# Heads in pairs on row halves, query copies on ScalarE, and a new order within a body

## The diff under test

Three things are done together. The query and the key of two heads are projected by one matmul each (Wq and Wk apart, head 2a in rows 0 to 63 and head 2a + 1 in rows 64 to 127), and the scores of both heads are made in one step from 64 rows each, neighbouring matmuls on different row halves; their banks are three, and the scan's sums share one bank, so that the scan does all chunks of one half of the channels first and reads each pair of B and C rows twice. The copy of the projections out of PSUM is ScalarE's and no longer VectorE's. The plan is written anew: most steps have ScalarE's copy half a slot behind TensorE's work, the expert mixture, the projections and the scan have other slots, and the output product of the first sequence (z, out) is in the next body, its last matmuls in two steps. The weights' set-up is left out below.

```diff
--- before.py
+++ after.py
@@ -92,7 +92,8 @@
         bdt = sb("bdt", [P, HALF])
         a_neg = sb("a_neg", [P, HALF, NS])
         d_skip = sb("d_skip", [P, HALF])
-        m_qk = sb("m_qk", [P, H, DM])
+        wq_t = sb("wq_t", [P, H // 2, P])
+        wk_t = sb("wk_t", [P, H // 2, P])
         wv_t = sb("wv_t", [P, NE * DH])
         wg_t = sb("wg_t", [P, 2, NE, H])
         wo_t = sb("wo_t", [DH, NE, DM])
...
@@ -186,8 +188,8 @@
         def bank(name):
             return ctx.enter_context(nc.psum_tensor(name, [P, 512], F32))
 
-        Y = [bank("Y0"), bank("Y1")]
-        S = [bank("S0"), bank("S1")]
+        Y = bank("Y")
+        S = [bank("S0"), bank("S1"), bank("S2")]
         Q, PT, O, X = bank("Q"), bank("PT"), bank("O"), bank("X")
 
 
...
@@ -247,76 +249,79 @@
                 for e in ENGINES:
                     PLAN[e].append((at.get(e, time), step))
 
+        def fills(time, *step):
+
+            plan(time, step, scalar=time + 0.5)
+
         plan(0.5, ("M2", "gate"))
         plan(1.0, ("M1", "start"))
         plan(1.5, ("M2", "project"))
         plan(2.0, ("M2", "residual"), sync=2.5)
         plan(3.5, ("M2", "scale"))
-        plan(1.5, ("A2b", "attn", 1))
-        plan(1.0, ("A2b", "face", 1, 3), scalar=1.5)
-        plan(2.0, ("A2b", "store", 1, 3))
-        plan(3.5, ("A2b", "read", 1))
-        for part in range(3):
-            plan(5.0 + 4 * part, ("A2a", "face", 0, part), scalar=5.5 + 4 * part)
-        plan(17.0, ("A2a", "face", 0, 3), scalar=17.5)
-        plan(22.5, ("A2a", "face", 1, 0))
-        plan(25.0, ("A2a", "face", 1, 1), scalar=25.5)
-        plan(29.0, ("A2a", "face", 1, 2))
+        fills(4.5, "M2", "transpose")
+        fills(7.0, "A0", "gates", 0)
+        fills(7.5, "A0", "gates", 1)
+        for j in range(4):
+            fills(8.0 + j, "A0", "values", j)
+            plan(9.0 + j, ("A0", "keep", j))
+        for d, t in enumerate((8.5, 9.5, 11.0, 12.0, 13.0, 13.5, 14.5), 1):
+            plan(t, ("A0", "rank", d))
+        plan(15.0, ("A0", "top2"), scalar=9.0)
+        plan(14.0, ("A0", "refetch"))
+        plan(15.5, ("A0", "turn"))
+        plan(16.0, ("A0", "spread", 0))
+        for rc, (t0, t1) in enumerate(((17.5, 18.5), (20.0, 21.0), (22.5, 23.5), (25.0, 26.0))):
+            fills(t0, "A0", "mix", rc, 0)
+            fills(t1, "A0", "mix", rc, 1)
+            plan(t0 + 1.0, ("A0", "put", rc, 0))
+            plan(t1 + 1.0, ("A0", "put", rc, 1))
+            if rc < 3:
+                plan(t1 + 0.5, ("A0", "spread", rc + 1))
+        plan(28.5, ("A0", "fetch", 0))
         plan(1.0, ("A2a", "fetch", 1))
-        plan(4.5, ("M2", "transpose"), scalar=5.0)
-        plan(4.5, ("A2b", "spread", 1))
+
+        for part, t in enumerate((5.0, 9.0, 14.0, 17.0)):
+            fills(t, "A2a", "face", 0, part)
+            plan(t + 1.0, ("A2a", "store", 0, part))
+        for part, t in enumerate((22.0, 26.5, 30.0)):
+            fills(t, "A2a", "face", 1, part)
+            plan(t + 1.0, ("A2a", "store", 1, part))
+        fills(0.0, "A2b", "face", 1, 3)
+        plan(1.0, ("A2b", "store", 1, 3))
+        plan(18.0, ("A2a", "attn", 0))
+        plan(19.0, ("A2a", "read", 0))
+        plan(27.0, ("A2a", "spread", 0))
+        plan(1.5, ("A2b", "attn", 1), sync=8.0)
+        for j, t in enumerate((0.5, 1.0, 2.5, 3.5)):
+            fills(t, "A2b", "z", 0, j)
+        plan(4.5, ("A2b", "read", 1))
+        plan(4.0, ("A2b", "spread", 1))
+        plan(5.5, ("A2b", "out_first", 0))
+        plan(6.5, ("A2b", "out", 0), vector=7.0, sync=7.5)
         for j in range(4):
-            plan(6.5 + j, ("A2b", "z", 1, j), scalar=7.0 + j)
-        plan(5.0, ("A0", "gates", 0), scalar=5.5)
-        plan(5.5, ("A0", "gates", 1), scalar=6.0)
-        plan(10.5, ("A2b", "out", 1))
-        for d in range(1, NE):
-            plan(6.0 + d / 2, ("A0", "rank", d))
-        plan(10.0, ("A0", "top2"), scalar=7.0)
-        for j in range(4):
-            plan(7.0 + j, ("A0", "values", j), scalar=7.5 + j)
-        plan(11.0, ("A0", "turn"))
-        plan(11.5, ("A0", "spread", 0))
-        for j in range(4):
-            plan(8.0 + j, ("A0", "keep", j))
-        plan(12.0, ("A0", "refetch"))
-        for rc in range(4):
-            t = 13.5 + 2 * rc
-            plan(t, ("A0", "mix", rc, 0), scalar=t + 0.5)
-            plan(t + 1, ("A0", "mix", rc, 1), scalar=t + 1.5)
-            for s in range(2):
-                plan(t + 1 + s, ("A0", "put", rc, s))
-            if rc < 3:
-                plan(t + 1, ("A0", "spread", rc + 1))
-        plan(24.0, ("A0", "fetch", 0))
+            fills(8.5 + j, "A2b", "z", 1, j)
+        plan(12.0, ("A2b", "out_first", 1))
+        plan(13.0, ("A2b", "out", 1), vector=13.5, sync=14.0)
+
         plan(16.0, ("M0", "norm"))
         plan(17.0, ("M0", "scale"))
-        plan(18.5, ("M0", "transpose"), scalar=19.0)
-        plan(18.0, ("A2a", "attn", 0))
-        for part in range(4):
-            plan(6.0 + 4 * part, ("A2a", "store", 0, part))
-        plan(23.5, ("A2a", "store", 1, 0))
-        plan(26.0, ("A2a", "store", 1, 1))
-        plan(29.5, ("A2a", "store", 1, 2))
-        plan(18.5, ("A2a", "read", 0))
-        plan(20.5, ("A2a", "spread", 0))
-        for j in range(4):
-            plan(23.5 + j, ("A2a", "z", 0, j), scalar=24.0 + j)
-            plan(21.0 + j, ("M0", "project", j), vector=21.0 + j)
-        plan(28.0, ("A2a", "out", 0), vector=28.5)
-        plan(22.5, ("M0", "conv", 0), vector=21.5)
-        plan(23.5, ("M0", "silu", 0))
-        plan(25.0, ("M0", "conv", 1), vector=24.5)
+        fills(18.0, "M0", "transpose")
+        for j, t in enumerate((19.0, 20.5, 21.5, 23.0)):
+            plan(t, ("M0", "project", j), scalar=t + 0.5, vector=t + 0.5)
+        plan(21.0, ("M0", "conv", 0), scalar=22.5)
+        plan(23.0, ("M0", "silu", 0))
+        plan(24.0, ("M0", "conv", 1), scalar=25.0)
         plan(26.0, ("M0", "silu", 1))
-        plan(27.5, ("M0", "xdbl"))
-        plan(28.5, ("M0", "dt", 0))
-        plan(29.5, ("M0", "dt", 1))
-        plan(30.5, ("M0", "log"))
+        plan(27.0, ("M0", "xdbl"), scalar=27.5, sync=28.0)
+        plan(28.5, ("M0", "dt", 0), scalar=29.0, vector=29.5)
+        plan(29.5, ("M0", "dt", 1), scalar=30.0, vector=30.5)
+        plan(31.0, ("M0", "log"))
         for c in range(NCH):
-            t = 2.5 + (13 * c) // 8
+            t = 1.5 + (7 * c // 2) / 2
             plan(t, ("M1", "chunk", c), vector=t + 1.5)
             plan(t + 2.5, ("M1", "times_c", c))
-            plan(t + 4.5 if c < NCH - 1 else 31.0, ("M1", "sum", c))
+            plan(t + 4.0, ("M1", "sum", c))
+        plan(19.0, ("M1", "half"))
         for e in ENGINES:
...
@@ -374,18 +379,18 @@
                     sp.wait_ge(s_xds.sem, s_xds.at(k, 1))
                     sp.dma_start(bc_dram[k], xdbl[RK:RK + 2 * NS, :]).then_inc(s_bcw.sem, 16)
                 elif (stage, name) == ("M1", "chunk"):
-                    if a[0] % 2 == 0:
-                        g = a[0] // 2
-                        rows = bc_dram[k, 2 * g:2 * g + 2, :]
-                        if g == 0:
-
-                            sp.wait_ge(s_dtx.sem, s_dtx.at(k, 1))
-                        else:
-                            sp.wait_ge(s_bm.sem, s_bm.at(k, 2 * (g - 1)))
-                        sp.dma_start(Bb[:, g % 2], grow(rows, 0, P)).then_inc(s_bb[g % 2].sem, 16)
-                        rows = bc_dram[k, NS + 2 * g:NS + 2 * g + 2, :]
-                        sp.wait_ge(s_cm.sem, s_cm.at(k, 2 * (g - 1)))
-                        sp.dma_start(Cb[:, g % 2], grow(rows, 0, P)).then_inc(s_cb[g % 2].sem, 16)
+                    c = a[0]
+                    g = c % (NCH // 2)
+                    rows = bc_dram[k, 2 * g:2 * g + 2, :]
+                    if c == 0:
+
+                        sp.wait_ge(s_dtx.sem, s_dtx.at(k, 1))
+                    else:
+                        sp.wait_ge(s_bm.sem, s_bm.at(k, c - 1))
+                    sp.dma_start(Bb[:, c % 2], grow(rows, 0, P)).then_inc(s_bb[c % 2].sem, 16)
+                    rows = bc_dram[k, NS + 2 * g:NS + 2 * g + 2, :]
+                    sp.wait_ge(s_cm.sem, s_cm.at(k, c - 1))
+                    sp.dma_start(Cb[:, c % 2], grow(rows, 0, P)).then_inc(s_cb[c % 2].sem, 16)
                 elif (stage, name) == ("M2", "gate"):
                     if isinstance(k, int) and k == 0:
...
@@ -516,13 +521,13 @@
                     nc.tensor.matmul(X[:, :], w_dt[:, m * P:(m + 1) * P], xdbl[0:RK, :], start=True, stop=True).then_inc(s_zt.sem, 1)
                 elif (stage, name) == ("M1", "sum"):
                     c = a[0]
-                    m = c % 2
-                    if c < 2:
-                        pe.wait_ge(s_y1.sem, s_y1.at(k, m - 1))
+                    m, g = divmod(c, NCH // 2)
+                    if g == 0:
+                        pe.wait_ge(s_y1.sem, s_y1.at(k, m))
                     pe.wait_ge(s_cm.sem, s_cm.at(k, c + 1))
                     for j in range(2):
```

(129 more changed lines are left out.)

## What the kernel has to compute

```python
# state space layer
dA = jnp.exp(jnp.einsum('bld,dn->bldn', dt, A))
dBx = jnp.einsum('bld,bln->bldn', dt, Bm) * xs[..., None]
def step(h, inp):
    dA_t, dBx_t, C_t = inp
    h = dA_t * h + dBx_t
    y = jnp.einsum('bdn,bn->bd', h, C_t)
    return (h, y)
y = (ys + xs * D) * jax.nn.silu(res)
out = y @ W_out
...
# attention layer
q = jnp.einsum('btc,hdc->bhtd', x, Wq)
k = jnp.einsum('btc,hdc->bhtd', x, Wk)
w, sel = jax.lax.top_k(jnp.einsum('btc,hec->bthe', x, Ws), K)
mix_v = jnp.einsum('bthk,bthke->bthe', jax.nn.sigmoid(w), jax.nn.one_hot(sel, E))
v = jnp.einsum('bthe,bted->bhtd', mix_v, jnp.einsum('btc,edc->bted', x, Wv))
probs = jax.nn.softmax(jnp.einsum('bhid,bhjd->bhij', q * scale, k), axis=-1)
attn = jnp.einsum('bhij,bhjd->bihd', probs, v)
_, sel_o = jax.lax.top_k(jnp.einsum('btc,hec->bthe', x, Wd), K)
mask_o = jax.nn.one_hot(sel_o, E).sum(axis=3)
res = jnp.einsum('bthe,bthd,efd->bthf', mask_o, attn, Wo).sum(axis=2)
```

## Where the time went without the edit

| | us |
|---|---|
| median of 3 runs | 1792.11 (1789.67 to 1795.54) |
| profiled execution's own time | 1800.12 |
| its span | 1798.3 |
| PE busy | 1414.1 (79%) |
| DVE busy | 1230.9 (68%) |
| ACT busy | 848.5 (47%) |
| POOL busy | 214.2 (12%) |
| DMA | 168.62 MB, mean 94 GB/s |

### One profiled run, no edit

One profiled execution on the slowest core, in us unless ns is written; L12 is line 12 of the kernel. 1 busy time (PEld: TensorE's weight loads), 2 busy tenths in 40 slices (PEclk: granted clock), 3 DMA queues, 4 the chain that ended last, 5 costly groups with the idle time before them and its releaser, 6 DMA issues. The chain is left out here.

```text
span 1798.3 us, 23830 instructions
## 1 busy us (share of the span) xinstructions
PE 1414.1 (79%) x7419; PEld 943.1 (52%) x7419; DVE 1230.9 (68%) x1496; ACT 848.5 (47%) x2062; POOL 214.2 (12%) x68
## 2 busy tenths in 40 slices
PE   3356566888988888888878888788988898888985
PEld 2012243556655555556555656466555665666664
DVE  0399898797869776987769775977688676323220
ACT  1323322544655455644565555645564455445652
POOL 0000030013010320113010300122011301120000
PEclk9868757898999999999999999999999999899996
DMA  3031334344452551544353532446263444344122
GB/s 68 22 126 57 114 91 113 91 106 128 90 105 86 131 131 43 136 103 128 68 127 96 135 95 55 129 109 143 50 141 85 122 99 77 68 90 70 37 42 46
DMA packets 242730, 168.62 MB, mean 94 GB/s; under 512 B 175280, under 2 KB 212384, under 8 KB 242592
## 3 DMA queue, kind: packets, MB, share of 16 engines
q1 hardware_dynamic: 76192, 124.97, 22.6%
q10 hardware_dynamic: 166400, 41.95, 16.9%
HBM read 120.21 MB, written 46.68 MB: 93 GB/s over the span
## 5 line engine op out<-in xcount | busy, mean ns | idle before, releaser
L1120 DVE TENSOR_REDUCE nmax<-S 128x2 f32<-128x512 f32 x256 | 175.6, 686 | 309.9 <-PE S L607 309.6
L524 PE MATMUL Y<-bx,cst 128*128 128x512 f32 x512 | 284.4, 684 | 49.4 <-DVE bx L1017 49.4
L607 PE MATMUL S<-hT,qs 128*128 128x256 f32 x1024 | 288.5, 407 | 36.0 <-DVE qs L1115 36.0
L1010 DVE TENSOR_TENSOR_SCAN bx<-dA,bx 128x1024 f32<-128x1024 f32 x128 | 303.2, 2369 | 13.2
L837 ACT ACTIVATE Pm<-S,nmax 128x256 f32<-128x256 f32 x512 | 236.7, 471 | 91.6 <-DVE nmax L1120 79.3
L744 ACT ACTIVATE dA<-dt,a_neg 128x510 f32<-128x510 f32 x256 | 169.8, 716 | 128.0 <-DVE bx L1010 86.6
L607 PEld LDWEIGHTS S<-hT,qs 128*128 128x128 f32 x1024 | 187.9, 204 | 61.6 <-DVE qs L1115 41.9
L616 PE MATMUL PT<-cst,Pm 128*128 128x128 f32 x1024 | 168.7, 290 | 56.5 <-ACT PTs L844 54.9
L844 ACT ACTIVATE PTs<-PT 128x512 f32<-128x512 f32 x256 | 154.3, 603 | 122.2 <-PE PT L616 65.8
L1169 POOL TENSOR_TENSOR bd<-mixT,cst 128x2048 f32<-128x2048 f32 x32 | 132.6, 4143 | 580.5 <-DVE mixT L1076 365.3
L524 PEld LDWEIGHTS Y<-bx,cst 128*128 128x128 f32 x512 | 109.2, 221 | 174.8 <-issue 122.4
(11 more groups left out here) (124 smaller groups left out, 1522.9 us busy)
## 6 DMA issues: line engine op xcount, KB each, us to landing
Bb<-bc_rows SPq DMA_DIRECT2D x64, 512.0 KB, 4.6
Cb<-bc_rows SPq DMA_DIRECT2D x64, 512.0 KB, 5.9
mixed_rows<-V SPq DMA_DIRECT2D x64, 256.0 KB, 2.2
v<-mixed_rows ACTq DMA_DIRECT2D x64, 256.0 KB, 6.3
attn_rows<-attn SPq DMA_DIRECT2D x64, 256.0 KB, 2.5
A2b<-attn_rows ACTq DMA_DIRECT2D x64, 256.0 KB, 6.5
proj_rows<-V SPq DMA_DIRECT2D x32, 256.0 KB, 2.1
P<-proj_rows ACTq DMA_DIRECT2D x32, 256.0 KB, 6.5
```

Of the source, the lines that this page charges most:

```text
L524: last = nc.tensor.matmul(Y[m][:, :], ident, bx[:, c % 3, j, :], start=(c < 2 and j == 0), stop=(c >= NCH - 2 and j == 1))
L607: last = nc.tensor.matmul(S[i % 2][:, it * L:(it + 1) * L], qs[:, i // 2 % 2, i % 2, it * P:(it + 1) * P], hT2[:, s * L:(s + 1) * L], star ...
L1010: nc.vector.tensor_tensor_scan(flat, dA[:, c % 2].rearrange("p j s t -> p (j s t)"), flat, 0.0, ALU.mult, ALU.add).then_inc(s_scan.sem, 1)
L1120: nc.vector.tensor_reduce(nmax[:, i % 2, :], S[i % 2][:, :].rearrange("p (i j) -> p i j", i=2), AX.X, ALU.max, negate=True).then_inc(s_mx. ...
```

## Forecast, written ahead of the run

TensorE, busy 83 of each 100 us, was taken to set the pace: 1792 - 115 (score work) - 20 (order) + 10 (tail and later copy) = 1667 us; predicted 1665 us, range 1595 to 1730, 0.90 faster.

## Timing with the edit

New time over old: 1.0367, so slower.

The changed kernel takes 1863.28 us (median of 4 runs, 1857.84 to 1863.48) against 1793.82 us of the kernel before (median of 4, 1789.67 to 1806.68): a ratio of 1.0367, 95% interval 1.0311 to 1.0424. It is slower by 69 us; 1665 us had been forecast.

What follows compares the result with a forecast made beforehand.

Steps and rivals of the forecast that it cites:

- The row halves run side by side: Score matmuls: with 64 channels per head on different row halves, neighbours overlap, taking 288.5 - 144.4 = 144 us off TensorE.
- some 115 us count: TensorE's path: of the 144 us removed some 115 shorten the kernel, as about one sixth of its time is idle.
- The spread-out order: Plan of a body: each copy half a slot behind its matmul should take another 20 us from TensorE's idle time.
- ScalarE has the room for the copies: Query copies: 128 leave VectorE (87 us) for ScalarE (77 us), which is busy 52 of each 100 us.
- The tail and a later copy on ScalarE's path: Sequence 0's product behind the last head, and a later copy on ScalarE's path, give back some 10 us.
- A fetch lands in time: B and C rows fetched for each chunk, 67 MB more; a B fetch lands in 4.6 us, a chunk has about 10.
- The rival with 1810 us: Row halves run one after the other, TensorE saves nothing, fetches and query copy cost 128 x 0.15 us; slower given 0.07.

## Afterwards

### Why the prediction was wrong

**The main cause: the kernel is paced by waits between the engines, slot by slot, more than by TensorE's work, and the new order and the copy on ScalarE add to these waits.** The forecast was 115 us for the work taken from TensorE, 20 us for the order, and 10 us given back: 125 us faster. The runs gave 23 us for pairing, and the order cost 62 us and the copy on ScalarE 30 us: 69 us slower. They show it in two halves.

1. *Work taken from TensorE is worth well under its size.* Pairing at the new order with the copies on VectorE was worth 1.0345 - 1.0218 = 1.3% of the time (23 us; the intervals, 1.0291 to 1.0400 and 1.0164 to 1.0272, don't touch), for 133 us of TensorE work removed. That is net of what comes with pairing: doubled fetches, one bank of sums, the output product in two steps. Score work by itself was varied in one run: when all score matmuls of the changed kernel were issued twice, TensorE had 112 us more busy time on them and the kernel took 45 us more, 40% of it.
2. *The order and the copy cost.* The new order put alone on the kernel before made it 3.45% slower (1861.7 against 1797.7 us) with the same matmuls. Moving the query copies from VectorE to ScalarE cost another 1.5% (30 us) on top of order and pairing. 3.45 - 1.3 + 1.5 = 3.7%, which is the measured loss, as it must be: each run has one thing more than the one before it.

Step by step:

- *The row halves run side by side and take 144 us of work off TensorE.* Right, and well sized: the scores went from 288.5 to 155.3 us busy, 133 us less.
- *Of that, some 115 us count, since TensorE is 83% busy and sets the pace.* This is the step that failed: pairing as a whole gained 23 us, and the doubled scores put the share of such work that counts at 40%, not 80%. A busy share of 83% was read as a bound. TensorE does its steps in the plan's order, and nearly all steps but the heads pass through one PSUM bank, so it waits for ScalarE or VectorE again and again. Between 600 and 1500 us the kernel before has one wait of more than 3.5 us in each body; the changed kernel has four, of 3.6 to 4.7 us, and the new order alone has four as well, of up to 5.0 us. With the score work gone the same number is left. "TensorEngine Tiling (Array Packing)" of the Trainium skill (Performance Considerations, PSUM Bottleneck) warns that tiling speeds up TensorE but not the copies out of PSUM. The trace agrees as far as it shows this: two of the four waits (23.1 and 18.2 us in all in that stretch) end with ScalarE's copy out of the shared bank, and a third (17.3 us) with a step of VectorE that reads it.
- *Not in the prediction at all: the clock.* The busy time that the scores gave back came back in the other matmuls. In one body the scores took 16.6 us less and the other matmuls 18 us more, as the granted clock went from 0.96 to 0.89. Behind stretches of 4 us with nearly no matmuls, the granted clock stood at 0.50, the level of 1.2 GHz, for 8 to 12 us. With the new order alone, the same matmuls cost 12.0 us more in a body of 16.8 us more, so the clock falls with the order's waits, whether or not there is less score work. When the scores were doubled, the mean clock rose from 0.87 to 0.89, and TensorE's busy time by only 69 us. That the clock is a consequence of the waits is what the rows show in order of time. By the estimate from the two levels, the lower clock costs about 10 us a body, as much as a body grew; how much of the loss would remain at a full clock wasn't measured.
- *The spread-out order takes 20 us from the idle time.* Wrong in sign: 3.45% is 62 us. One cause of it is shown in the changed kernel: the new slots put two of GpSimd's operations on the mask of the output product in each body over a scan, which then takes 5.62 us for 2.29 us, and TensorE stands still behind it. With these operations cut to 1/32 the changed kernel took 1836.3 us (27 us less), while the kernel before gained nothing from the same cut (1800.0 us). The new order alone has the longer scans too (326.7 us in all, against 303.2 us before).
- *ScalarE has the room for the copies.* Half idle it was (49% busy after), but the copy stands between the exponentials and the copy of the turned probabilities that TensorE waits for next. It cost 30 us at the new order and 4.5% (some 75 us) at the old one. At the new order the collisions were in that difference too; with them gone in both kernels, copies on VectorE and one fetch later were still worth 1.6%.
- *The tail and a later copy on ScalarE's path give back some 10 us.* Too small: the copy alone cost 30 us, and the part of the kernel behind the start of the last scan, which has heads too, took 22.8 us more.
- *A fetch lands in time, so doubled fetches are free.* The fetches of B and C do land in 4.6 and 4.9 us (medians). With the order of before they weren't harmless: row halves at the old order were 5.5% slower with VectorE's copies and 10% slower with ScalarE's. There a read-back which ScalarE waits for started 6.2 us after its store instead of 2.4 us, with a pair of fetches ahead of the store in the same queue, and TensorE waited 9.3 us instead of 4.2 us. How much of the 5.5% is the fetches, the one bank of sums or the two heads at once was not separated.
- *The rival with 1810 us* (row halves one after the other) had the right side for a wrong reason: the halves overlap, and the loss came from elsewhere.

What stays open: of the 62 us of the order, 22 to 27 us are shown as collisions (in the changed kernel). Moving the fetch that ScalarE issues ahead of another waited-for copy gained nothing (1871.2 us), since the wait reappeared at another matmul. With copies on VectorE, that fetch moved and the masks cut, 1808.8 us remained, 0.8% over the kernel before. Which steps of the new plan hold the remainder wasn't found.

### What to carry to other kernels

In a kernel whose engines do their steps in a fixed order, a busy share near 80% does not say that this engine's work is the bound: double one of its costs, or look at who releases the others, before taking work from it. Price a copy or a helper operation by what stands right behind it in its queue, not by the engine's idle share. And read the granted clock with the idle gaps: when the stalls stay, work that is taken away can come back as slower matmuls.

### What the runs showed of the hardware that was not expected

- A scan of 128x1024 float32 that starts 0.53 us after a GpSimd tensor operation of 4.00 us takes 5.62 us instead of 2.29 us: it ends 2.15 us after GpSimd does, so it seems to wait for GpSimd and then to run nearly its whole length. A multiplication of two SBUF tiles that starts 1.36 us after such an operation takes 4.08 us instead of 1.22 us. The other way round, a GpSimd operation that started 0.37 us after a scan took 5.38 us instead of 3.66 us at its shortest, and the scan kept its 2.29 us.
- After stretches of 4 us with 0.57 and 0.12 us of TensorE work the granted clock was 0.50 for 12 and 8 us, and after one with 0.76 us of work it stayed at 1.00.
- Score matmuls of 64 rows on the two row halves, each 425 ns long, cost 0.152 us busy each (155.3 / 1024), and those of 128 rows 0.282 us (288.5 / 1024).
